# Repeated TensorE products into a spare PSUM bank at the head of three attention layers

### What is the reference?

```python
q = heads(h @ Wq + bq); k = heads(ctx @ Wk + bk); v = heads(ctx @ Wv + bv)
s = clip(q @ k.T * 8 ** -0.5, -1e4, 1e4)
x = x + merge(softmax(s) @ v) @ Wo + bo
```

### What does the change do?

After the jobs of the first step, TensorE multiplies the transposed layer input hT (128 x 256, float32) ten times with its own first 128 columns into PSUM bank psO, which nothing has used yet. In every step with n below 0, behind that step's scores, it also repeats one score product of batch 0 three times into psO (512 columns in the context layers, 256 in the self-attention). Nothing reads these products, and no semaphore was added.

```diff
@@ -802,6 +802,7 @@
     NPS, NPT = 3, 5 if clamp else 8
     NSU = H * SPB
     NH = B * H
+    WARM = 10
     LEAD, PREP, STAGE, EARLY, DVE_SPLITS = (HH + 6, 38, 7, 3, 1) if from_ctx else (HH + 10, 52, 9, 4, 3)
     LATE_V = H + 7
     APART, BACK = (4, 6) if from_ctx else (9, 9)
@@ -1299,9 +1300,19 @@
                     ins = nc.tensor.transpose(at.rearrange("p h w -> p (h w)"), ot[g % 2][:, t * P:(t + 1) * P], m.ident[:])
                 ins.then_inc(group_turned, 1)
 
+            def warm_up():
+                for _ in range(WARM):
+                    nc.tensor.matmul(psO[:, 0], hT[:, 0:P], hT[:], start=True, stop=True)
+
+            def stay_warm(hd):
+                for _ in range(3):
+                    nc.tensor.matmul(psO[:].rearrange("p g s -> p (g s)")[:, 0:keys], QR[0][0:PAIR, hd, 0:P], KR[0][0:PAIR, hd, :], start=True, stop=True)
+
             for n in range(FIRST, LAST):
                 for job in jobs[n]:
                     run(job)
+                if n == FIRST:
+                    warm_up()
                 if n >= 7 and (n - 7) % HG == 0 and (n - 7) // HG < NH // HG:
                     turn_group((n - 7) // HG)
                 ahead = n + LEAD
@@ -1310,6 +1321,8 @@
                         scores(ahead // H, ahead % H * SPB + u)
                     if 0 <= n < NH and u < NU:
                         scores_turned(n // H, n % H, u)
+                if n < 0:
+                    stay_warm(min(ahead, H - 1))
                 if n % WG == 1 and 0 <= n - WG - 1 < NH:
                     weigh(n - WG - 1)
```

### Where does the old version spend its time?

The page is one execution under the profiler, slowest core; times in us unless marked ns, Lnnn a source line. Parts: engine busy times, 40 slices in busy tenths (PEclk is TensorE's granted clock), DMA queues, the critical chain, the costliest instruction groups (busy, mean ns, idle before and its releaser), DMA issues. The chain is left out here.

```text
span 2205.0 us, 37324 instructions
## 1 busy us (share of the span) xinstructions
PE 1954.8 (89%) x12447; PEld 1164.0 (53%) x12447; DVE 1396.6 (63%) x3189; ACT 1111.8 (50%) x2819; POOL 672.8 (31%) x965
## 2 busy tenths in 40 slices
PE   6779999989997788867999998887999999699996
PEld 3535455434443455645666666665666666344443
DVE  6468889745453665487666666675666665566673
ACT  4325555644431467333555554432666666266763
POOL 7453432111102441300111111734433332523312
PEclk9959999999998799888999999896999999699997
DMA  1044132088661331001000000101000000443421
GB/s 43 4 106 92 49 81 52 2 200 198 155 155 31 93 89 39 26 10 38 2 1 1 2 1 5 36 23 45 1 1 1 1 1 1 107 90 76 87 55 31
DMA packets 118059, 111.96 MB, mean 51 GB/s; under 512 B 56165, under 2 KB 93840, under 8 KB 115856
## 3 DMA queue, kind: packets, MB, share of 16 engines
q1 hardware_dynamic: 79984, 91.76, 17.4%
q0 software_dynamic: 4608, 16.78, 3.1%
q10 hardware_dynamic: 33280, 1.05, 0.7%
HBM read 93.36 MB, written 15.20 MB: 49 GB/s over the span
## 5 line engine op out<-in xcount | busy, mean ns | idle before, releaser
L1126 DVE TENSOR_REDUCE L_xattn_mx<-L_xattn_psS 128x1 f32<-128x512 f32 x512 | 326.3, 683 | 119.3 <-PE L_xattn_psS L1264 115.5
L1374 ACT ACTIVATE L_xattn_PT<-L_xattn_psT 128x512 f32<-128x512 f32 x512 | 283.2, 600 | 95.6 <-PE L_xattn_psT L1276 89.9
L747 ACT ACTIVATE L_attn_pr<-L_attn_psS,L_attn_negm 128x256 f32<-128x256 f32 (+1 forms) x512 | 221.9, 445 | 52.8 <-PE L_attn_psS L658 34.2
L1264 PE MATMUL L_xattn_psS<-L_xattn_KR,L_xattn_QR 72*128 72x512 bf16 x512 | 212.4, 420 | 33.2 <-DMA L_xattn_QR<-L_xattn_q_parts 16.7
L521 DVE TENSOR_REDUCE L_attn_negm<-L_attn_psS 128x2 f32<-128x512 f32 x256 | 165.0, 686 | 116.4 <-PE L_attn_psS L648 116.2
L1276 PE MATMUL L_xattn_psT<-L_xattn_QR,L_xattn_KR 75*128 75x256 bf16 x1024 | 197.8, 278 | 3.8 <-ACT L_xattn_PT L1374 1.6
L1290 PE MATMUL L_xattn_psO<-L_xattn_PT,L_xattn_V 128*32 128x256 f32 x2048 | 190.9, 394 | 3.1 <-ACT L_xattn_PT L1374 1.1
L648 PE MATMUL L_attn_psS<-L_attn_qk 64*128 64x256 f32 x1024 | 145.6, 402 | 9.3 <-ACT L_attn_pr L747 9.2
L2296 DVE TENSOR_TENSOR L_ffn_act<-L_ffn_act,L_ffn_cwb 128x512 f32<-128x512 f32 x128 | 85.1, 689 | 100.6 <-ACT L_ffn_act L2464 76.7
L445 POOL TENSOR_TENSOR L_attn_qk<-L_attn_rotc,L_attn_rots 128x512 f32<-128x512 f32 x64 | 81.1, 1267 | 209.9 <-DVE L_attn_rotc L509 160.8
L2464 ACT ACTIVATE L_ffn_act<-L_ffn_psU 128x512 f32<-128x512 f32 (+1 forms) x132 | 78.4, 597 | 131.8 <-PE L_ffn_psU L2395 127.9
(11 more groups left out here) (625 smaller groups left out, 3889.2 us busy)
## 6 DMA issues: line engine op xcount, KB each, us to landing
L_ffn_cwb<-L_ffn_weights_by_expert SPq DMA_DIRECT2D x32, 512.0 KB
L_ffn_cwb<-L_ffn_weights_by_expert POOLq DMA_DIRECT2D x32, 512.0 KB, 10.0
L_xattn_KR<-L_xattn_k_parts SPq DMA_DIRECT2D x84, 192.0 KB
L_xattn_QR<-L_xattn_q_parts SPq DMA_DIRECT2D x28, 288.0 KB
L_xattn_k_parts<-L_xattn_ks SPq DMA_DIRECT2D x48, 128.0 KB, 2.4
L_attn_QR<-L_attn_q_parts SPq DMA_DIRECT2D x14, 288.0 KB
L_attn_KR<-L_attn_k_parts SPq DMA_DIRECT2D x42, 96.0 KB
L_xattn_q_parts<-L_xattn_qs SPq DMA_DIRECT2D x48, 64.0 KB, 2.1
```

The lines of the kernel that those rows point to most:

```text
L747: ins = nc.scalar.activation(pr[n % 3][:, r, t, 0:width], psS[(2 * n + r) % 3][:, t, 0:width], ACT.Exp, bias=negm[:, n % 4, t, r:r + 1], a ...
L1126: nc.vector.reduce_max(mx[:, b % 2, u, hd:hd + 1], psS[n % 2][:], AX.X).then_inc(s_used, 1)
L1264: ins = nc.tensor.matmul(psS[n % 2][:, i * keys:(i + 1) * keys], QR[b % NB][0:PAIR, hd, t * P:(t + 1) * P], KR[b % NB][0:PAIR, hd, :], sta ...
L1374: nc.scalar.activation(PT[n % NPT][:, 2 * u:2 * u + 2], psT[i % NPS][:], ACT.Exp).then_inc(exp_ready, 1)
```

### What were the times without the change?

| what | value |
| --- | --- |
| median of three runs | 2209.34 us (2208.55 to 2212.76) |
| span of the profiled execution, first to last instruction | 2205.0 us |
| TensorE matmuls busy | 1954.8 us, 89% |
| VectorE busy | 1396.6 us, 63% |
| ScalarE busy | 1111.8 us, 50% |
| mean granted TensorE clock | 0.926 |

### Faster or slower?

Slower: a run takes 1.1% more time than it did.

The changed kernel took 2236.20 us (median; 2224.92 to 2239.41), and the kernel before, measured beside it, 2211.05 us. The ratio is 1.0108, with an interval of 1.0079 to 1.0137: the change makes the kernel about 24 us slower. (The ratios here are estimates with an interval of their own and differ a little from the quotient of two medians.)

The account below looks back on a forecast made before the run. Slow TensorE bounds early steady steps; VectorE's maxima, TensorE's job products and transfers bound leads. Steady savings 2, 4, 2.5 us and about 2 per longer lead, minus costs 2 and 1.5, give 9 us less: 2200 us, range 2191 to 2211.

Parts of the forecast that it names:

- Where the change acts: Heads of three layers: TensorE at half clock, granted clock 0.50 in the first layer's lead and well into its steady steps.
- Ten products fill the wait for the first parts: Wait before first scores: ten take about 8.5 us at half clock, fitting first and third layers, 2 us too long in second.
- The clock rises early in the lead: Leads: clock rises early, TensorE being as closely filled as before the rise seen; no time given for the rise.
- Three spare products add 0.63 us per step and nearly fit under VectorE: Lead steps: at full clock three spare products add 0.63 us, beside two VectorE maxima of 0.68, nearly fitting.
- The way to slower: Leads: clock stays half, spare products add 1.2 us to 28 long steps, some 20 us after overlap, 2229 us; slower 0.12.
- The savings of 8.5 us in the first steady steps and 4 us in faster jobs: First steady steps save 2, 2.5, 4 us in layers one, two, three; job products about 2 in each longer lead.

### Why was the prediction wrong?

The prediction was 2200 us, faster by 9 us, and the kernel became slower by about 24 us (ratio 1.0108, 1.0079 to 1.0137). The main cause: in the context layers' leads the clock did not rise on spare products of 72 rows, so the three of each lead step ran at half clock, 1.28 us a step, on an engine that they made the bottleneck. The three leads (a lead runs from a layer's first score to its first transposed score) together grew from 84.42 to 109.09 us, by 24.67 us, and with the spare products of the lead left out they took 83.91 us and the kernel 2202.74 us, 0.9997 of the time before.

- **Where the change acts: right.** It was said that the heads of the three layers run at half clock, with the first steady steps bound by TensorE. After the change the clock is 0.50 over the context layers' leads and 0.54 over the self-attention's.
- **Ten products fill the wait for the first parts: they fit into it, but were put too dear and did not fill it.** They were put at 8.5 us at half clock, a fit in the context layers and 2 us too long in the self-attention. They took 5.66, 5.66 and 4.48 us: the clock rose while they ran in the first two layers, and had not yet fallen in the last. From the first Q projection to the first scores it took 0.06, 0.74 and 0.46 us longer than before. But the wait outlasts them: TensorE then idles 3.17, 1.43 and 4.63 us, and in the two context layers the clock is at half again by the first spare products.
- **The clock rises early in the lead, since TensorE is then as closely filled as before the rise that the trace showed: wrong, and this is the step that failed.** TensorE was busy for 40.09 of 41.23 us in the first lead and 40.43 of 41.57 in the last, and the clock was 0.50 throughout. The prediction looked at how full the engine was, not at what filled it. The spare products have 72 rows (72x512 in the profile's rows). With 128 rows in their place, the clock over the first lead was 0.94 (float32) or 0.85 (bf16); with 72 rows of the very same float32 weights it was 0.50. The self-attention's lead began at full clock with either of these float32 fillers: with 72 rows it fell in the fourth lead step, behind three steps without a gap (0.54 over the lead), with 128 rows it stayed (1.00). The trace of before held the hint: in the first layer, scores and transposed scores of 72 and 75 rows, with one pair of small 128-row products among them, filled TensorE from 152 us on at half clock, and the rise fell together with the first products with V, from 157.81 us on, which have 128 rows. The Trainium skill says on its page "TensorE: Matmul & The Clock Gate", in the section "What's actually happening", that a monitor sets the clock by how busy TensorE has been lately. Read as the profile's busy share, that would have had the clock up in these leads; here the measurement decides, since 97% busy went with 0.50, and a smaller share, 24.74 of 28.75 us, with 0.94.
- **Three spare products add 0.63 us per step and nearly fit under VectorE: right for the full clock, but priced for a clock that did not come.** Three of 128 rows in bf16 took 0.65 us at full clock, and the last context layer's lead, at 1.00, then took 29.25 us against 29.13 before. In the changed kernel three took 1.28 us in the context layers. A step of two scores and three spare products is 2.13 us where VectorE's two maxima need 1.37, so TensorE set the pace, and VectorE's busy time, almost unchanged at about 21 us a long lead, was spread over 41 us.
- **The way to slower: it is what happened.** Clock at half through the leads, 1.2 us in each of 28 long steps, 20 us after overlap, 2229 us: the long leads grew by 10.68 and 12.44 us, the self-attention's, not counted there, by 1.55. The prediction gave slower a chance of 0.12; it had the price of this way right and misjudged whether the clock would rise.
- **The savings of 8.5 us in the first steady steps and 4 us in faster jobs: not there, and with the clock up only in part.** From a layer's first transposed score to its 101st such instruction the three layers took 57.40, 64.17 and 47.74 us before and 57.69, 63.94 and 48.60 after. With 128-row float32 products the same stretches took 57.83, 60.73 and 47.50 us, 3.25 less than before in all, nearly all of it in the self-attention: in the context layers the clock was at half again in the first steady steps, whose products are mostly of 72 and 75 rows. The leads were shorter there by 1.80, 0.95 and 1.21 us, spare products included; in the context layers they end in a wait for the rows of maxima to land (1.65 us in the first, 1.08 before). That kernel took 2195.11 us, 0.9949 of the time before (0.9913 to 0.9984), about 11 us less (3.5 to 19 by the interval). Leads and first steady steps show some 7 of these, in one trace of each kernel. How much of the rest is the change stays open: the mean granted clock of the kernel before alone went from 0.915 to 0.932 over its 20 runs.

### What carries over to other kernels?

Before you fill a wait to bring TensorE's clock up, look in the trace at the shape of the products that ran before each rise, and not only at the busy share: here fillers of 128 rows had the clock at 0.82 to 1.00 over the leads, and fillers of 72 rows at 0.50 to 0.54. Price a filler at half clock too, and put it only where the engine has that much time to spare: if the clock does not come, the filler is pure load. Look as well at what is left of the wait behind the filler: with 3.17 and 4.63 us left the clock had fallen before the first spare products ended, with 1.43 us left it was still at full when the scores began.

### What did the runs show of the hardware?

With TensorE filled almost without a gap the granted clock still stayed at half level (1.2 of 2.4 GHz) for whole leads of 41 us when the filler had 72 rows. The granted clock over the lead of the first context layer, by what the filler was:

| filler | bf16 | float32 |
| --- | --- | --- |
| 72 rows | 0.50 | 0.50 |
| 128 rows | 0.85 | 0.94 |

All four had ten 128-row float32 products ahead of this lead; the clock rose during these and was at half again in the first group of fillers. In the self-attention, where the lead began at full clock, unbroken work with 72-row fillers in float32 let it fall within four steps, and with 128-row ones it stayed at 1.00. What lies between 72 and 128 rows was not tried. The fillers of 72 rows in bf16 came from other operands than the rest; those in float32 had the same weights, and differ in rows alone.
